# Two-layer transformer kernel on 8 cores: last attention rows ahead of the block-0 feed-forward, and slot fills spread between the maxima

## The chip, the cores and the metric

The kernel runs as one program on the 8 cores of one Trainium2 chip. Each core works for itself, with no exchange between cores. The time is device microseconds of the slowest core, from the start of an execution to its end. The "span" of a core is from its first to its last instruction, so it is a little shorter. Engines: PE is TensorE (matrix multiply, in program order), ACT is ScalarE, DVE is VectorE, POOL is GpSimd, and SP only issues transfers. Each engine runs its own list of instructions in order; they wait for each other by semaphores.

## The reference

The input `x` is 2 sequences of 1024 rows of 128 numbers. Two layers are computed, each as `x = x + attention(norm(x)) + feed_forward(norm(x))`.

- Layer 0's attention part has one head of 128: layer norm, q, k and v projections, unit length and rotation of q and k, gates that accumulate over the sequence, causal softmax over 1024 keys, output projection plus residual, then a layer norm and a gelu MLP of 512 (`m1`, `m2` below). Its feed-forward part has 128 to 512 (silu times linear), two layers of 512 to 512 with gelu, and one back to 128 (`z`, `h1`, `h2`, `y` below).
- Layer 1's attention part convolves each column over three neighbours (sequences of 256), projects, and runs a 16-head bf16 attention. Its feed-forward part starts with a 16-head float32 attention over 256-row sequences (in this kernel the two kinds of attention are the eight groups of the "ring"), then routes each row to 2 of 8 experts with 512 hidden units, and ends with a layer norm.

## The kernel before

**Work split.** Four cores share one sequence of 1024 rows. Every core does layer 0 for all 1024 rows, as two blocks of 512 rows (block 0 and 1), and of layer 1 only its own 256 query rows against all keys.

**Units.** A unit is a small piece of layer 0 named `(kind, block, part)`. Each engine has a function `unit` that runs its side: PE the matmuls, ACT or DVE what reads the result out of PSUM. `h2` and `m1` have four parts of a block, each 128 rows of hidden units by 512 columns; `mt` turns the normalised rows (four transposes), `y` and `m2` are the second layers (16 small matmuls each), `x2` is the norm ahead of the MLP (DVE statistics, POOL inverse root). The three later PSUM banks 5 to 7 go round among the units (`unit_banks`), and a unit's matmul waits for the reader of the bank's last content.

**Layer 0 attention rows.** Row tile `qt` (0 to 7) goes through: `scores(qt)` on PE (L902 ff.) into banks 0 and 1, `peak(qt)` on DVE (the maximum, L539), `exps_0(qt)` on ACT (L1365), transposes of the probabilities on PE into banks 2 and 3 (L928), a copy to `probs_t` on ACT (L1380), which has one buffer and so waits for the weighing of the tile before, the weighing on PE (L938) and `keep(qt)` on DVE (L548). The lists `BESIDE` and `TAIL` (L83 ff.) say which units stand between these steps, in the same order on PE, ACT and DVE. PE computes `scores(qt + 1)` ahead of the transposes of `qt`, and puts one list of units ahead of the transposes and one behind them.

**The passage to layer 1.** `keys_values(s)` (L941) turns the normalised rows of block `s` (L781), projects the keys of the float32 attention (L966 or L960) and its values (L969). For `s = 1` it also picks the core's own 256 rows with eight matmuls a tile (L954) and projects their queries (L963). DVE's `split_rest` (L575) splits keys and queries into three bf16 parts whose sum is exact enough, and `convolve` (L583) does the convolution of a block in three instructions. DVE's order is: split of keys 0, convolution 0, `m2` of block 1 with its norm, split of keys 1, split of queries, convolution 1.

**Slots.** The parts are spread over 20 "slots": 16 key slots (pair of heads by block) and 4 query slots (a group of four heads). `fill_slots` runs three matmuls (keys, L984) or six half ones (queries, L992) on PE, and ACT copies the result out (L1406 keys, one copy; L1412 queries, two). Fill `i` waits until slot `i - 2` is copied out; two PSUM banks alternate. `SLOTS` is the order of the 20.

**The ring.** For each of 8 groups, eight maxima are computed: PE's `peak_scores` (L1061, two matmuls of 512 columns into one of two pairs of banks) and DVE's reduction over 1024 (L627). POOL splits a group's eight maxima, PE turns them (L1068), DVE copies them, and SP sends them into the query slots (L1667). Then `key_scores` (L1083), exponentials (L1462) and sums (L1097) run in 64 steps, with the maxima of later groups between. `RING_START` is what goes ahead of the first key scores: 11 maxima, and the turn of group 0 behind the eighth. The first `key_scores` waits for all 20 slots and for the transfer of group 0's maxima. `FILLS[i]` says how many slot fills follow item `i` of `RING_START`. In the kernel before, one slot is filled inside the tail of layer 0, six behind the last `m2`, three behind `keys_values(1)`, and ten between the items of `RING_START`; the first maximum waits for the first query slot, the eleventh.

Of the kernel before, what the change touches and what calls it, by code (L numbers as in the profile page):

```python
# [31 lines left out]
KT = SEQ // P  # L32
# [22 lines left out]

FIRST_SLOTS = 7
SLOTS = [("k", 0, u) for u in range(FIRST_SLOTS)]
for _g in range(GROUPS):
    SLOTS += [("k", 1, 2 * _g), ("k", 1, 2 * _g + 1), ("q", 0, _g)] + [("k", 0, FIRST_SLOTS)] * (_g == 0)


AHEAD = 11
FILLS = (0, 0, 1, 0, 1, 0, 1, 4, 1, 1, 1, 0)
TWO_PEAKS = (0, 1, 3, 7, 12, 17, 22, 27)
# [10 lines left out]
def parts(kind, n, first=0, end=FC):  # L75
    return [(kind, n, k) for k in range(first, end)]
# [8 lines left out]
          ([("x2", 0, 0)] + parts("h1", 1, 3, 4), parts("h2", 1, 0, 1)), (parts("h2", 1, 1, 2), parts("h2", 1, 2, 3)),  # L85
          (parts("h2", 1, 3, 4) + [("mt", 0, 0)], parts("m1", 0)), ([("m2", 0, 0)], []))
TAIL = ([("x2", 1, 0), ("y", 1, 0)], [("mt", 1, 0)] + parts("m1", 1), [("m2", 1, 0)])
EARLY_BANKS, LATER_BANKS = range(2, 8), range(5, 8)
# [102 lines left out]
def build(nc, t, out):  # L191
    ctx = ExitStack()
    with ctx:
# [172 lines left out]
        def _(dve):  # L366
# [193 lines left out]
            peak(0)  # L560
            for qt in range(KT):
                divide(qt)
                if qt + 1 < KT:
                    peak(qt + 1)
                if qt:
                    keep(qt - 1)
                units(*BESIDE[qt][0])
                for step in beside.get(qt, ()):
                    step(1)
                units(*BESIDE[qt][1])  # L570
            keep(KT - 1)
            for u in TAIL[0]:
                unit(*u)

# [23 lines left out]


            split_rest(0, 0, "k_hi_kept", ps[:, 1, :], k_parts, blk(0), "k_parts_kept")  # L600
            convolve(0)
            for u in TAIL[2]:
                unit(*u)
            layer1_norm(1)
            split_rest(1, 1, "k_hi_kept", ps[:, 1, :], k_parts, blk(1), "k_parts_kept")
            split_rest(0, 0, "q_hi_kept", ps[:, 0, OWN:2 * OWN], q_parts, slice(0, OWN), "q_parts_kept")
            convolve(1)
# [168 lines left out]
        def _(pe):  # L776
# [135 lines left out]

            scores(0)
            for qt in range(KT):
                if qt == 0:
                    unit(*BESIDE[0][0][0])
                if qt + 1 < KT:
                    scores(qt + 1)
                for u in BESIDE[qt][0][qt == 0:]:
                    unit(*u)  # L920
                pe.wait_ge(S["exp_done"], qt + 1)
                if qt == 0:
                    for bank in (2, 3):
                        pe.wait_ge(S[TAKEN_OVER[bank][0]], TAKEN_OVER[bank][1])
                else:
                    pe.wait_ge(S["p_t_kept"], qt)
                for kt in range(qt + 1):
                    ins = nc.tensor.transpose(ps[:, 2 + kt // 4, tile(kt % 4)], probs[:, qt % 2, tile(kt)], ident)  # L928
                ins.then_inc(S["p_t_psum"], 1)
                for u in BESIDE[qt][1]:  # L930
                    unit(*u)
                pe.wait_ge(S["p_t_kept"], qt + 1)
                if qt:
                    pe.wait_ge(S["av_kept"], qt)
                else:
                    pe.wait_ge(S[TAKEN_OVER[4][0]], TAKEN_OVER[4][1])
                for kt in range(qt + 1):
                    ins = mm(ps[:, 4, 0:P], probs_t[:, tile(kt)], v_tok[:, tile(kt)], start=kt == 0, stop=kt == qt)  # L938
                ins.then_inc(S["av_ready"], 1)

            def keys_values(s):  # L941

                pe.wait_ge(landed["w1"], 16)
                pe.wait_ge(S["l_n"], s + 1)
                if s:
                    pe.wait_ge(S["m2_kept"], BLOCKS)
                turn((0, 7)[s], lambda j: stage[:, s, tile(j)]).then_inc(S["l_t_psum"], 1)
                if s:

                    pe.wait_ge(S["picked"], CHUNKS)  # L950
                    for i in range(OT):
                        for c in range(CHUNKS):
                            n = OT * c + i
                            ins = mm(ps[:, 0, tile(i)], stage[:, n // BT, tile(n % BT)], picked_ident[:, tile(c)],  # L954
                                     start=c == 0, stop=c == CHUNKS - 1)
                        if i == 0:

                            pe.wait_ge(S["l_t_kept"], 2)
                            pe.wait_ge(S["k_parts_kept"], 1)
                            mm(ps[:, 1, :], wcol("k"), x3_t[:, blk(1)], start=True, stop=True).then_inc(S["lk_ready"], 1)  # L960
                    ins.then_inc(S["own_psum"], 1)
                    pe.wait_ge(S["own_ready"], 1)
                    mm(ps[:, 0, OWN:2 * OWN], wcol("q"), x3_own, start=True, stop=True).then_inc(S["lq_ready"], 1)  # L963
                else:
                    pe.wait_ge(S["l_t_kept"], 1)
                    mm(ps[:, 1, :], wcol("k"), x3_t[:, blk(0)], start=True, stop=True).then_inc(S["lk_ready"], 1)  # L966
                    pe.wait_ge(S["av_kept"], KT)
                for j in range(BT):
                    ins = mm(ps[:, 4 + s, tile(j)], x3_t[:, tile(s * BT + j)], wcol("v"), start=True, stop=True)  # L969
                ins.then_inc(S["lv_ready"], 1)  # L970

            def fill_slots(first, end):
# [22 lines left out]

            for u in TAIL[0]:
                unit(*u)
            keys_values(0)
            for u in TAIL[1]:
                unit(*u)  # L1000
            fill_slots(0, 1)
            for u in TAIL[2]:
                unit(*u)
            fill_slots(1, FIRST_SLOTS)
            keys_values(1)


# [43 lines left out]
            def peak_scores(n):  # L1051

                g, a, _, h, qt = peak_of(n)
                if n % (2 * GH) == 0:
                    if a:
                        pe.wait_ge(slots_loaded[g % GROUPS], 16 * 2 * GH)
                    else:
                        pe.wait_ge(S["slots_kept"], SLOTS.index(("q", 0, g)) + 1)
                bank = ring_bank()
# [110 lines left out]
            pe.wait_ge(S["lv_kept"], 1)  # L1170
            fill_slots(FIRST_SLOTS, FIRST_SLOTS + 3)
            pe.wait_ge(S["q_parts_kept"], 1)
            def ring_work(kind, n):
# [4 lines left out]

            filled = FIRST_SLOTS + 3
            for i, item in enumerate(RING_START):  # L1180
# [55 lines left out]
        def _(act):  # L1236
# [130 lines left out]

            exps_0(0)
            for qt in range(KT):
                if qt == 1:  # L1370
                    decay_exp(1)
                    units(BESIDE[qt][0])
                if qt + 1 < KT:
                    exps_0(qt + 1)
                if qt != 1:
                    units(BESIDE[qt][0])
                act.wait_ge(S["p_t_psum"], qt + 1)
                if qt:
                    act.wait_ge(S["av_ready"], qt)
                fn(probs_t[:, 0:(qt + 1) * P], ps[:, 2:4, :].rearrange("p a b -> p (a b)")[:, 0:(qt + 1) * P],  # L1380
                   ACT.Copy).then_inc(S["p_t_kept"], 1)
                units(BESIDE[qt][1])

            def norm_turned(s):
# [30 lines left out]

            units(TAIL[0])
            norm_turned(0)
            first_keys(0)
            units(TAIL[1])
            values(0)  # L1420
            fill_slots(0, 1)

            fn(warm, eps0, ACT.Sqrt)
            fill_slots(1, 3)
            root(1, 2, "l_var")
            fill_slots(3, FIRST_SLOTS)
            norm_turned(1)
            first_keys(1)
            act.wait_ge(S["own_psum"], 1)
            fn(x3_own, ps[:, 0, 0:OWN], ACT.Copy).then_inc(S["own_ready"], 1)  # L1430
            act.wait_ge(S["lq_ready"], 1)
            fn(q_parts[:, 0, :], ps[:, 0, OWN:2 * OWN], ACT.Copy).then_inc(S["q_hi_kept"], 1)
            fn(warm, eps0, ACT.Exp)
            fill_slots(FIRST_SLOTS, FIRST_SLOTS + 3)
            values(1)
            fill_slots(FIRST_SLOTS + 3, len(SLOTS))

# [68 lines left out]
        def _(pool):  # L1506
# [38 lines left out]
            pool.wait_ge(S["h2_ready"], BLOCKS * FC)  # L1545
            g.memset(va[0], 1.0).then_inc(S["values_set"], 1)
            inverse_root(0, "l_var", 1, EPS0, "l_rs")
            inverse_root(1, "m_var", 2, EPS0, "m_rs")
            pool.wait_ge(S["av_ready"], KT)
# [214 lines left out]
```

## Time and profile before

| | us |
|---|---|
| median of 3 runs (lowest to highest) | 324.97 (324.12 to 343.66) |
| the profiled execution's time | 323.39 |
| its span, core 7, the slowest (of 319.1 to 321.6) | 321.6 |
| PE busy in it | 293.7 (91%) |
| DVE, ACT busy | 195.0, 201.9 |

How to read it: all rows of the trace are of core 7 unless they say another core, with times from the start of its span. The busy time of an engine is the sum of its instructions; PE's are pipelined, so a busy PE is not always at its peak. PEclk is the mean granted TensorE clock as a share of the full 2.4 GHz.

### The profile page before, as it was taken

The page shows a single profiled execution, that of the slowest core. Times are in us where ns is not written, and L with a number is a line of the kernel's source. Part 1 is how long each engine was busy: PE and PEld are TensorE (multiplying, and loading weights), DVE is VectorE, ACT ScalarE, POOL GpSimd, SP SyncE. Part 2 cuts the span into 40 slices and gives each one's busy share as a digit, 9 for nine tenths or more (in the row PEclk, how much of TensorE's full clock was granted, in tenths as well). Part 3 has the DMA queues.
Part 4 walks back from the last instruction along what each step waited for, and adds up shares of the span by engine and source line. Part 5 has one row for each costly group of instructions (what it writes and reads, how often), then busy time and mean ns, then how long its engine had stood idle before and what let it go on. Part 6 is the DMA issues. An engine that isn't in the chain of part 4 may idle for free.

```text
span 321.6 us, 4791 instructions; the slowest of 8 cores (319.1 to 321.6 us)
## 1 busy us (share of the span) xinstructions
PE 293.7 (91%) x1768; PEld 164.4 (51%) x1768; DVE 195.0 (61%) x358; ACT 201.9 (63%) x374; POOL 44.7 (14%) x83
## 2 busy tenths in 40 slices
PE   8999979978899999898977989999999989989993
PEld 3455534535445554785642435544434443448993
DVE  3868694996805402265467696588888996424214
ACT  2577975794346457206662775567677879985453
POOL 0092030000003204034020531011001102000000
PEclk9999998999999999999997999999999999999999
DMA  6983120000001200008000043100110000000000
GB/s 146 319 254 57 70 92 5 0 2 0 0 0 12 88 0 0 3 0 260 4 0 0 3 152 112 43 12 10 13 15 1 3 1 3 0 2 1 2 0 16
DMA packets 11367, 13.67 MB, mean 43 GB/s; under 512 B 5192, under 2 KB 8272, under 8 KB 10960
## 3 DMA queue, kind: packets, MB, share of 16 engines
q1 hardware_dynamic: 11344, 13.37, 14.7%
q8 instruction: 14, 0.23, 0.3%
q14 instruction: 9, 0.07, 0.1%
HBM read 12.86 MB, written 0.46 MB: 41 GB/s over the span
## 4 chain that ended last, share of the span: by engine, by line
PE 58%; ACT 17%; DVE 17%; issue 3%; POOL 3%; DMA 1%; ACTq 0%; DVEq 0%; POOLq 0%
PE ps L795 10%; PE ps L1061 8%; PE ps L1083 6%; PE ps L1097 6%; ACT qk L1462 5%; PE ps L1166 5%; PE ps L1218 4%; DVE neg_m L627 4%; PE ps L802 3%; PE ps L867 2%; PE ps L938 2%; PE ps L909 2%; PE ps L984 2%; DVE st L372 1%; DMA big<-in_L_attn_x 1%
## 5 line engine op out<-in xcount | busy, mean ns | idle before, releaser
L627 DVE TENSOR_REDUCE neg_m<-ps 128x1 f32<-128x1024 f32 x64 | 76.0, 1221 | 17.6 <-PE ps L1061 17.4
L1462 ACT ACTIVATE qk<-ps 128x512 f32<-128x512 f32 (+1 forms) x128 | 73.0, 600 | 17.6 <-PE ps L1083 17.0
L795 PE MATMUL ps<-we,wf 128*128 128x512 f32 x128 | 59.4, 610 | 2.7 <-ACT we L1267 2.7
L795 PEld LDWEIGHTS ps<-we,wf 128*128 128x128 f32 x128 | 23.9, 195 | 29.6 <-issue 28.6
L1083 PE MATMUL ps<-qslot,kslot 128*128 128x256 bf16 x128 | 24.4, 275 | 0.9 <-issue 0.9
L1083 PE MATMUL ps<-qk,kslot 128*128 128x256 bf16 x128 | 23.0, 275 | 0.4
L1061 PE MATMUL ps<-kslot,qslot 128*128 128x512 bf16 x64 | 19.6, 398 | 3.1 <-DVE neg_m L627 1.6
L1083 PEld LDWEIGHTS ps<-qslot,kslot 128*128 128x128 bf16 x128 | 10.2, 97 | 20.2 <-ACT qk L1462 8.4
L1097 PE MATMUL ps<-qk,wf 128*32 128x256 f32 x256 | 20.5, 391 | 0.0
L1497 ACT ACTIVATE qk<-ps,cols 128x256 f32<-128x256 f32 x32 | 12.8, 474 | 11.8 <-PE ps L1166 11.7
L1061 PE MATMUL ps<-kslot,qk 128*128 128x512 bf16 x64 | 19.1, 380 | 1.2 <-DVE neg_m L627 1.1
L788 PE MATMUL ps<-big,wf 128*128 128x512 f32 x32 | 15.3, 604 | 2.2 <-issue 1.9
L1406 ACT ACTIVATE kslot<-ps,cst 128x512 bf16<-128x512 f32 x16 | 10.7, 685 | 9.8 <-PE ps L984 9.7
L1166 PE MATMUL ps<-stage_t,we 128*128 128x256 f32 x64 | 16.4, 389 | 0.0
L539 DVE TENSOR_REDUCE nm<-ps 128x1 f32<-128x128 f32 (+7 forms) x8 | 6.1, 758 | 16.4 <-PE ps L911 16.3
L751 DVE SCALAR_TENSOR_TENSOR stage<-ps,gates,stage 128x128 f32<-128x128 f32 x14 | 4.3, 347 | 19.0 <-PE ps L1218 19.0
L1218 PEld LDWEIGHTS ps<-we,qk 128*128 128x128 f32 x128 | 15.3, 192 | 0.3
L1218 PE MATMUL ps<-we,qk 128*128 128x128 f32 x128 | 15.4, 275 | 0.0
L1083 PEld LDWEIGHTS ps<-qk,kslot 128*128 128x128 bf16 x128 | 9.7, 98 | 10.5 <-ACT qk L1462 5.1
L984 PE MATMUL ps<-big,we 128*128 128x512 bf16 x48 | 13.0, 396 | 1.0 <-ACT qslot L1412 0.6
L1365 ACT ACTIVATE qk<-ps,nm 128x128 f32<-128x128 f32 (+7 forms) x8 | 5.9, 741 | 12.0 <-DVE nm L539 12.0
L1576 POOL CAST m_split<-neg_m 128x8 bf16<-128x8 f32 x8 | 1.5, 190 | 83.5 <-DVE neg_m L627 83.5
(244 smaller groups left out, 482.9 us busy)
## 6 DMA issues: line engine op xcount, KB each, us to landing
we<-in_L_ffn_We SPq DMA_DIRECT2D x2, 1024.0 KB, 7.8
wf<-in_wf SPq DMA_DIRECT2D x1, 1280.0 KB, 18.1
rot<-in_rot SPq DMA_DIRECT2D x1, 1024.0 KB, 12.2
wf<-in_wf SPq DMA_DIRECT2D x1, 1024.0 KB, 14.7
w<-in_w SPq DMA_DIRECT2D x1, 960.0 KB, 9.6
we<-in_sel_k SPq DMA_DIRECT2D x1, 768.0 KB, 4.6
we<-in_sel_q SPq DMA_DIRECT2D x1, 768.0 KB, 4.8
w<-in_w SPq DMA_DIRECT2D x1, 580.0 KB, 16.3
```

Of the source, the lines that this page charges most:

```text
L627: v.tensor_reduce(neg_m[:, g % 2, at:at + 1], pair, AX.X, ALU.max, negate=True).then_inc(S["ring_free"], 1)
L788: ins = mm(ps[:, b, :], wf[:, WF[w] + fc * P:WF[w] + (fc + 1) * P], xn_t[:, blk(n)], start=True, stop=True)
L795: ins = mm(ps[:, bank, :], wf[:, at:at + P], src[:, blk(fc)], start=fc == 0, stop=fc == FC - 1)
L984: ins = mm(ps[:, bank, :], sel_k[:, at:at + P], k_parts[:, part, blk(s)], start=part == 0, stop=part == PARTS - 1)
L1061: ins = mm(ps[:, bank + f, :], qslot[a][:, own_slot(h), tile(qt)], kslot[a][:, h // 2, blk(f)], start=True, stop=True)
L1083: ins = mm(ps[:, score_bank(n), pair * OWN:(pair + 1) * OWN], kslot[a][:, h // 2, tile(s)], qslot[a][:, own_slot(h), :], start=True, stop= ...
L1097: ins = mm(ps[VW * i:VW * (i + 1), 7, 0:OWN], va[a][:, s, GH * (g % GROUPS) + i, :], probs_of(a, step, (i % 2) * 2 * OWN + (i // 2) * OWN, ...
L1166: ins = mm(ps[:, 2 * (e % 2) + half, m * OWN:(m + 1) * OWN], we1[:, at:at + P], o1_t, start=True, stop=True)
L1218: ins = mm(ps[:, bank, tile(j)], qk[:, e % 2, fc * OWN + j * P:fc * OWN + (j + 1) * P], we2[:, at:at + D], start=fc == 0, stop=fc == FC - 1)
L1406: ins = fn(kslot[0][:, u, blk(s)], ps[:, slot_bank(i), :], ACT.Identity, bias=cst[:, CST["ones"]:CST["ones"] + 1])
L1462: fn(probs_of(a, step, par * 2 * OWN, 2 * OWN), ps[:, score_bank(n), :], ACT.Exp, scale=HEAD_SCALE[a]).then_inc(S["probs_done"], 1)
L1497: fn(qk[:, e % 2, fc * OWN:(fc + 1) * OWN], ps[:, 2 * (e % 2) + fc // 2, (fc % 2) * OWN:(fc % 2 + 1) * OWN], ACT.Gelu, bias=col("be1", e * ...
```

## The change

- The last two rows of layer 0's attention are reordered. The loop runs over tiles 0 to 5 as before; then come the scores of 7, the turn of 6, the last h2 part of block 1, the turn of 7, the weighing of 6, `mt` of block 0 with one m1 part, and the weighing of 7. ACT copies row 6's turned probabilities ahead of row 7's exponentials.
- The rest of block 0's MLP follows (`m1` parts 1 to 3), then `y` of block 1, `mt` of block 1, `m2` of block 0, `m1` and `m2` of block 1. `keys_values(0)` now stands behind all of this.
- `keys_values(1)` does the own rows and the query projection ahead of block 1's keys. Between and behind them stand three slot fills: `("k", 0, 0)`, `("q", 0, 0)` and `("k", 1, 0)`. DVE splits the queries ahead of block 1's keys.
- The first maximum waits for these three slots, the fifth for five, and each later group of maxima for the slots of its own (`SLOTS_OF`). The other 17 fills stand behind the items of `RING_START`.
- ACT's table loads for the square root and the exponential are put at new places, and POOL does block 1's root ahead of block 0's last.

```diff
-FIRST_SLOTS = 7
-SLOTS = [("k", 0, u) for u in range(FIRST_SLOTS)]
-for _g in range(GROUPS):
-    SLOTS += [("k", 1, 2 * _g), ("k", 1, 2 * _g + 1), ("q", 0, _g)] + [("k", 0, FIRST_SLOTS)] * (_g == 0)
+FIRST_SLOTS = 3
+SLOTS = [("k", 0, 0), ("q", 0, 0), ("k", 1, 0), ("k", 0, 1), ("k", 1, 1)]
+for _g in range(1, GROUPS):
+    SLOTS += [("k", s, u) for u in (2 * _g, 2 * _g + 1) for s in range(2)] + [("q", 0, _g)]
+SLOTS_OF = [3, 10, 15, 20]
+FIRST_PAIRS = 5
-FILLS = (0, 0, 1, 0, 1, 0, 1, 4, 1, 1, 1, 0)
+FILLS = (1, 1, 1, 1, 1, 1, 1, 4, 1, 2, 1, 2)
-          (parts("h2", 1, 3, 4) + [("mt", 0, 0)], parts("m1", 0)), ([("m2", 0, 0)], []))
-TAIL = ([("x2", 1, 0), ("y", 1, 0)], [("mt", 1, 0)] + parts("m1", 1), [("m2", 1, 0)])
+          (parts("h2", 1, 3, 4), [("mt", 0, 0)] + parts("m1", 0, 0, 1)))
+TAIL = (parts("m1", 0, 1) + [("x2", 1, 0), ("y", 1, 0)], [("mt", 1, 0), ("m2", 0, 0)] + parts("m1", 1), [("m2", 1, 0)])
...
@@ VectorE
+            keep(KT - 2)
+            divide(KT - 1)
             keep(KT - 1)
-            for u in TAIL[0]:
-                unit(*u)
+            units(*TAIL[0], *TAIL[1])
...
+            units(*TAIL[2])
+            layer1_norm(1)
             split_rest(0, 0, "k_hi_kept", ps[:, 1, :], k_parts, blk(0), "k_parts_kept")
             convolve(0)
-            for u in TAIL[2]:
-                unit(*u)
-            layer1_norm(1)
+            split_rest(0, 0, "q_hi_kept", ps[:, 0, OWN:2 * OWN], q_parts, slice(0, OWN), "q_parts_kept")
             split_rest(1, 1, "k_hi_kept", ps[:, 1, :], k_parts, blk(1), "k_parts_kept")
-            split_rest(0, 0, "q_hi_kept", ps[:, 0, OWN:2 * OWN], q_parts, slice(0, OWN), "q_parts_kept")
             convolve(1)
@@ TensorE (turn_probs and weigh are the two halves of the old loop body)
+            scores(KT - 1)
+            turn_probs(KT - 2)
+            for u in BESIDE[KT - 2][0]:
+                unit(*u)
+            turn_probs(KT - 1)
+            weigh(KT - 2)
+            for u in BESIDE[KT - 2][1]:
+                unit(*u)
+            weigh(KT - 1)
...
                     ins.then_inc(S["own_psum"], 1)
+                    turn(7, lambda j: stage[:, 1, tile(j)]).then_inc(S["l_t_psum"], 1)
                     pe.wait_ge(S["own_ready"], 1)
                     mm(ps[:, 0, OWN:2 * OWN], wcol("q"), x3_own, start=True, stop=True).then_inc(S["lq_ready"], 1)
+                    pe.wait_ge(S["l_t_kept"], 2)
+                    pe.wait_ge(S["k_parts_kept"], 1)
+                    mm(ps[:, 1, :], wcol("k"), x3_t[:, blk(1)], start=True, stop=True).then_inc(S["lk_ready"], 1)
+                    fill_slots(0, 1)
...
                 ins.then_inc(S["lv_ready"], 1)
+                if s:
+                    fill_slots(1, FIRST_SLOTS)
...
-            for u in TAIL[0]:
-                unit(*u)
+            for units in TAIL:
+                for u in units:
+                    unit(*u)
             keys_values(0)
-            for u in TAIL[1]:
-                unit(*u)
-            fill_slots(0, 1)
-            for u in TAIL[2]:
-                unit(*u)
-            fill_slots(1, FIRST_SLOTS)
             keys_values(1)
...
-                        pe.wait_ge(S["slots_kept"], SLOTS.index(("q", 0, g)) + 1)
+                        pe.wait_ge(S["slots_kept"], SLOTS_OF[g])
+                if n == GH:
+                    pe.wait_ge(S["slots_kept"], FIRST_PAIRS)
...
-            fill_slots(FIRST_SLOTS, FIRST_SLOTS + 3)
-            pe.wait_ge(S["q_parts_kept"], 1)
...
-            filled = FIRST_SLOTS + 3
+            filled = FIRST_SLOTS
@@ ScalarE
+            probs_turned(KT - 2)
+            exps_0(KT - 1)
+            units(BESIDE[KT - 2][0])
+            probs_turned(KT - 1)
+            units(BESIDE[KT - 2][1])
...
-            units(TAIL[0])
+            for several in TAIL:
+                units(several)
+            fn(warm, eps0, ACT.Sqrt)
             norm_turned(0)
+            root(1, 2, "l_var")
             first_keys(0)
-            units(TAIL[1])
             values(0)
-            fill_slots(0, 1)
-
-            fn(warm, eps0, ACT.Sqrt)
-            fill_slots(1, 3)
-            root(1, 2, "l_var")
-            fill_slots(3, FIRST_SLOTS)
-            norm_turned(1)
-            first_keys(1)
             act.wait_ge(S["own_psum"], 1)
             fn(x3_own, ps[:, 0, 0:OWN], ACT.Copy).then_inc(S["own_ready"], 1)
+            norm_turned(1)
             act.wait_ge(S["lq_ready"], 1)
             fn(q_parts[:, 0, :], ps[:, 0, OWN:2 * OWN], ACT.Copy).then_inc(S["q_hi_kept"], 1)
+            first_keys(1)
+            fill_slots(0, FIRST_SLOTS)
+            values(1)
             fn(warm, eps0, ACT.Exp)
-            fill_slots(FIRST_SLOTS, FIRST_SLOTS + 3)
-            values(1)
-            fill_slots(FIRST_SLOTS + 3, len(SLOTS))
+            fill_slots(FIRST_SLOTS, len(SLOTS))
@@ GpSimd
+            inverse_root(1, "m_var", 2, EPS0, "m_rs")
             inverse_root(0, "l_var", 1, EPS0, "l_rs")
-            inverse_root(1, "m_var", 2, EPS0, "m_rs")
```

## Rows read from the trace of the kernel before

**Rows 1.** Spans of the cores: span and mean granted TensorE clock.
```profile
core 0: 319.6 us, clock 0.998
...
core 7: 321.6 us, clock 0.989
```
**Rows 2.** PE around row tile 7: timeline (first row), then chain of waits (start, length).
```profile
120.45 3.65 PE L795 MATMUL ps<-we,wf 128*128 128x512 f32 x8
...
129.66 1.56 PE ps L938 x14
...
135.71 1.03 ACT rot L1380
...
138.84 3.57 PE ps L802 x32
```
**Rows 3.** ScalarE in the timeline, 121 to 127 us (start, length).
```profile
121.97 1.11 ACT L1365 ACTIVATE qk<-ps,nm 128x1024 f32<-128x1024 f32 x1 [2.45 <-DVE nm L539]
...
123.20 1.28 ACT L1272 ACT_TABLE_LOAD   x1
...
124.49 0.69 ACT L1272 ACTIVATE we<-ps,cols 128x512 f32<-128x512 f32 x1
...
125.08 0.77 ACT L1275 ACTIVATE stage_t<-ps,cols 128x512 f32<-128x512 f32 x1
125.74 0.92 ACT L1380 ACTIVATE rot<-ps 128x896 f32<-128x896 f32 x1
```
**Rows 4.** VectorE in the timeline, block 1's last addition and norm.
```profile
155.41 0.69 DVE L463 TENSOR_TENSOR big<-big,ps 128x512 f32<-128x512 f32 x1 [5.96 <-PE ps L802]
...
158.00 1.11 DVE L380 TENSOR_SCALAR stage<-big,mv,rs 128x128 f32<-128x128 f32 x4
```
**Rows 5.** VectorE in the timeline, splits of keys and queries, convolution of block 1.
```profile
162.90 0.69 DVE L579 TENSOR_TENSOR stage<-ps,big 128x512 f32<-128x512 f32 x1 [3.79 <-ACT big L1392]
...
164.75 0.42 DVE L579 TENSOR_TENSOR stage<-ps,big 128x256 f32<-128x256 f32 x1
...
165.88 0.48 DVE L588 TENSOR_SCALAR big<-big,cols 128x512 f32<-128x512 f32 x1
...
167.19 0.75 DVE L592 SCALAR_TENSOR_TENSOR big<-big,cols 128x512 f32<-128x512 f32 x1
```
**Rows 6.** Slots and ring's start: timeline, chain (two short rows), reductions by line.
```profile
155.98 1.34 ACT L1406 ACTIVATE kslot<-ps,cst 128x512 bf16<-128x512 f32 x2 [2.06 <-PE ps L984]
...
159.24 1.33 ACT L1406 ACTIVATE kslot<-ps,cst 128x512 bf16<-128x512 f32 x2 [0.32 <-PE ps L984]
...
169.07 1.02 PE L1061 MATMUL ps<-kslot,qslot 128*128 128x512 bf16 x4 [1.38 <-ACT qslot L1412]
...
182.25 1.67 SPq L1667 DMA_DIRECT2D qslot<-m_t  x2
...
185.05 1.19 ACT L1412 ACTIVATE qslot<-ps 48x512 bf16<-48x512 f32 x2 [0.40 <-PE ps L992]
...
186.35 0.60 PE L1083 MATMUL ps<-qslot,kslot 128*128 128x256 bf16 x4 [0.90 <-issue]
...
177.21 0.65 PE ps L984 x3
...
185.02 0.43 PE ps L1061 x2
...
L627 DVE TENSOR_REDUCE neg_m<-ps x20: 1214/1216/1225, 169.7 to 199.9; 128x1 f32<-128x1024 f32 x20
```
**Rows 7.** Core 7's windows (granted clock third from the end); core 0's lines L1061, L1083 (ns; starts).
```profile
170.00:172.00 2.00, 1.11 (x4) 0.43 (x4) 2.00 (x2) 0.00 (x0) 0.00 (x0) 0.72 0.00 0
172.00:174.00 2.00, 2.00 (x7) 0.66 (x5) 1.28 (x2) 0.67 (x1) 0.00 (x0) 0.50 0.00 0
174.00:176.00 2.00, 1.90 (x8) 0.50 (x6) 1.81 (x2) 0.62 (x2) 0.00 (x0) 0.93 0.00 0
...
L1061 PE MATMUL ps<-kslot,qslot x64: 376/379/390, 168.2 to 217.4; 128*128 128x512 bf16 x64
...
L1083 PE MATMUL ps<-qslot,kslot x128: 269/273/283, 184.4 to 243.2; 128*128 128x256 bf16 x128
```

More of the change, by code:

```diff
@@ L560, in _ @@
             peak(0)
-            for qt in range(KT):
+            for qt in range(KT - 1):
                 divide(qt)
-                if qt + 1 < KT:
-                    peak(qt + 1)
+                peak(qt + 1)
                 if qt:
@@ L911, in scores, with turn_probs @@
                 mm(ps[:, qt // 4, m:m + P], ident_b[:, :], mask_b[:, :], start=False, stop=True).then_inc(S["s_ready"], 1)
[L913 to L919, printed above, removed]
-                    unit(*u)
+            def turn_probs(qt):
                 pe.wait_ge(S["exp_done"], qt + 1)
@@ L929, in _, with weigh @@
                 ins.then_inc(S["p_t_psum"], 1)
-                for u in BESIDE[qt][1]:
-                    unit(*u)
+            def weigh(qt):
                 pe.wait_ge(S["p_t_kept"], qt + 1)
@@ L939, in _ @@
                 ins.then_inc(S["av_ready"], 1)
+            scores(0)
+            for qt in range(KT - 2):
+                if qt == 0:
+                    unit(*BESIDE[0][0][0])
+                scores(qt + 1)
+                for u in BESIDE[qt][0][qt == 0:]:
+                    unit(*u)
+                turn_probs(qt)
+                for u in BESIDE[qt][1]:
+                    unit(*u)
+                weigh(qt)
+            scores(KT - 1)
[5 more added lines that the diff above has]
+            for u in BESIDE[KT - 2][1]:
+                unit(*u)
+            weigh(KT - 1)
             def keys_values(s):
@@ L946, in keys_values @@
                     pe.wait_ge(S["m2_kept"], BLOCKS)
-                turn((0, 7)[s], lambda j: stage[:, s, tile(j)]).then_inc(S["l_t_psum"], 1)
-                if s:
+                if s == 0:
+                    turn(0, lambda j: stage[:, 0, tile(j)]).then_inc(S["l_t_psum"], 1)
+                    pe.wait_ge(S["l_t_kept"], 1)
+                    mm(ps[:, 1, :], wcol("k"), x3_t[:, blk(0)], start=True, stop=True).then_inc(S["lk_ready"], 1)
+                    pe.wait_ge(S["av_kept"], KT)
+                else:
                     pe.wait_ge(S["picked"], CHUNKS)
@@ L994, in fill_slots @@
                     ins.then_inc(S["slots_ready"], 1)
-            for u in TAIL[0]:
-                unit(*u)
+            for units in TAIL:
+                for u in units:
+                    unit(*u)
             keys_values(0)
-            for u in TAIL[1]:
-                unit(*u)
-            fill_slots(0, 1)
-            for u in TAIL[2]:
-                unit(*u)
-            fill_slots(1, FIRST_SLOTS)
             keys_values(1)
@@ L1366, in exps_0, with probs_turned @@
                    bias=nm[:, qt % 2:qt % 2 + 1], accum_out=sm[:, qt % 2:qt % 2 + 1]).then_inc(S["exp_done"], 1)
[L1368 to L1376, printed above, removed]
+            def probs_turned(qt):
                 act.wait_ge(S["p_t_psum"], qt + 1)
@@ L1381, in _ @@
                    ACT.Copy).then_inc(S["p_t_kept"], 1)
-                units(BESIDE[qt][1])
+            exps_0(0)
+            for qt in range(KT - 2):
+                if qt == 1:
+                    decay_exp(1)
+                    units(BESIDE[qt][0])
+                exps_0(qt + 1)
+                if qt != 1:
+                    units(BESIDE[qt][0])
+                probs_turned(qt)
+                units(BESIDE[qt][1])
+            probs_turned(KT - 2)
[3 more added lines that the diff above has]
+            units(BESIDE[KT - 2][1])
             def norm_turned(s):
```

8 lines of the change are left out of this document (removed).

## The prediction

> **What bounds the kernel now.** I read the spans of the cores first: core 7, the slowest, is the one profiled, 2.0 us over core 0 [rows 1]. The profiled execution took 323.39 us with a span of 321.6, and is 1.58 us under the median of the runs shown, 324.97. All sums are made on core 7's trace and then taken off both.
>
> Then the chain of waits from 118 us on. Up to the first maxima of the second attention it is a hand-over from one engine to the next: TensorE (PE) is the base, and it breaks off wherever PE waits for ScalarE or VectorE: at the probabilities of row tile 7, at both turned norms, at the slots. In the timeline I looked for four marks. PE is free of row 7's scores at 120.45 [rows 2]. Block 1's last addition starts at 155.41, as soon as the last `m2` has ended, and its normalised rows are done at 159.11 [rows 4]. The first maximum's matmuls start at 169.07. The first key scores (L1083) start at 186.35, 0.11 us after the last slot copy (185.05 + 1.19 = 186.24), while the transfer of the turned maxima was issued at 182.25 [rows 6]: the slots were last, not that transfer. From there on the chain runs through the ring, in which nothing depends on when it began. So the change is worth what it moves the start of L1083.
>
> **The change, part by part.** (a) PE from 120.45 to the end of the last `m2`. No matmul is added or removed; block 0's turn, keys and values and one slot fill, which stood inside this stretch, move behind it. Streaming costs: an h2 unit 3.43 (eight records of 512 columns, which end at 3.65 with the drain), the m1 units of a block the same, as they are eight records of the same shape; a record of 128 columns 0.1115 (14 in 1.56, 32 in 3.57) [rows 2]. That makes turns of seven and eight tiles 0.8 and 0.89, weighing of rows 6 and 7 1.56 and 1.79, a y or m2 unit 3.57, an mt 0.45. Sum in the new order: 0.8 + 3.43 + 0.89 + 1.56 + 0.45 + 3.43 (m1, in two pieces) + 1.79 + 3.57 + 0.45 + 3.57 + 3.43 + 3.57 = 26.94.
> The stalls in it. Row 6 is turned at once, 120.5 to 121.3, as its exponentials were long done. ScalarE copies it (0.92) until 122.4, loads the Exp table (1.28, like L1272's load) and does row 7's exponentials (1.11 and a short read of the sum) until 125.0 [rows 3]. PE ends the h2 unit at 124.75 and waits 0.25. Turn 7 ends at 125.9, weighing 6 at 127.45, mt at 127.95. ScalarE's next are load and gelu of h2 (1.28 + 0.69) until 127.0, then row 7's copy, which has one buffer and so waits for weighing 6, 127.6 to 128.6 (1.03 [rows 2]), then the turned norm (0.77 [rows 3]) until 129.45. PE stands from 127.95 to 129.5: 1.5 us, a new stall in the place of the one ahead of weighing 7. The last m1 gelu ends 0.9 after its matmul with nothing on PE to cover it (the slot fill did before), so block 1's `m2` waits 1.0. The end: 120.5 + 26.94 + 0.25 + 1.5 + 1.0 + 0.3 for drains = 150.5, against 155.35. The norm that mt of block 1 needs is no stall: row 7 is kept at 132.7, statistics, POOL's root and the norm take until 136.9, and PE comes there at 138.3.
> (b) From there to the first maximum. From the addition to normalised rows it takes 3.7 [rows 4]: 150.55 to 154.25. PE does block 0's turn, keys and values inside this. Then VectorE sets the pace: split of block 0's keys 1.85, convolution 2.06, split of the queries 1.2, split of block 1's keys 1.85 (both splits 2.98 from start to start of the next step, the convolution 165.88 to 167.94) [rows 5]. PE's and ScalarE's parts end ahead of each: 16 picking records (1.78), copy and projection of the queries (1.3) are there at 157.9 where VectorE comes at 158.2, and block 1's keys at 159.3 where it comes at 159.4. So the last split ends at 161.25, the third slot's fill at 162.1, its copy at 162.85, and the first maximum starts at 162.9, 6.2 earlier than 169.07. The second convolution ends at 163.3, where the first scores arrive at 163.5: no slack and no cost.
> (c) The ring's start now holds 17 slots instead of 10. ScalarE: 14 key copies of 0.67 (1.34 for two) and 3 query pairs of 1.19 [rows 6] make 13.0, from 165.0 on, as block 1's values (some 0.6) and an Exp load with its trial activation (1.5) stand ahead. PE: 17 fills of 0.65, 11 maxima of 0.43 [rows 6] and a turn: 16.0. VectorE: 11 reductions of 1.2 [rows 6]: 13. Three engines are nearly full, so bounds first. From below, ScalarE without a gap: last copy at 178.0. From above, no overlap at all: a key fill and its copy 0.81 + 0.69 + 0.1 = 1.6, a query one 2.1, in all 28.7, less 0.8 for the first fill: 192.9. Stepped through in order: fills 3 and 4 under the first two maxima, then one fill per maximum, where PE waits now for a reduction, now for a copy; maximum 7 at 170.7; four fills in a row, each waiting for the copy two before it, until 174.3; VectorE's eighth reduction ends at 173.0 and POOL's split some 1.3 later, so the turn is at 174.4; then fills and maxima 8 to 10 at ScalarE's pace, the last query copies 180.4 to 181.6. That is 0.21 us of idle per slot above the lower end. The nearest row is the run of slots before the maxima: copies started at 155.98 and, four later, at 159.24, with 2.7 of copying between, so 0.15 of idle each [rows 6]. I take 181.6, near that row. L1083 starts at 181.75, 4.6 earlier. The transfer of the maxima, issued at about 175.0, landed before within 186.35 - 182.25 = 4.1, so at 179.1 at the latest: covered by 2.5. Of the 6.2 won up to the first maximum, 1.6 go back into the longer start of the ring.
> (d) SP's loads behind the last slot move with it; those behind the y unit go out 4 us earlier, under m1 and m2 as before. POOL's two roots change places, since in the old order one would wait for what waits for the other; no cost. ScalarE's four table loads stay four.
> Profiled: 323.39 - 4.6 = 318.8. Median: 324.97 - 4.6 = 320.4 us.
>
> **A clock that fell.** Core 7's granted clock was 0.50 from 172 to 174 us, the lower level (1.2 GHz), and between the levels in the windows to both sides, together some 3.4 us at the lower one, after PE had stood waiting around the first maximum; core 0's matmuls there kept their 390 ns at most [rows 7]. Core 0 went from first maximum to first key scores in 184.4 - 168.2 = 16.2, core 7 in 17.25: the fall cost 1.05. My steps have none, so 1.05 of the 4.6 is the fall's absence, and a core like core 0 gains 3.55; core 7, which reached the ring 0.9 late, stays the slowest.
> The Trainium skill (TensorE: Matmul & The Clock Gate, Part 1: The HAM clock gate) says that the array falls to half rate after idling and must work again to leave it. By that rule the stalls of 1.0 and 0.85 in PE's queue ahead of the new first maximum could bring the fall back; the sum by it is that of rival 2.
>
> **Rivals.** 1. The fills and copies don't overlap (slower). Place: the 17 fills between maxima. A maximum stands in PE's queue ahead of each fill and waits for a reduction, ScalarE starves, and its late copy holds a later fill. Price: ScalarE's idle time per slot; from (186.24 - 178.0) / 17 = 0.48 on nothing is won, above it the kernel is slower; at 0.6 the median is 327, with no overlap 331.6. For it: before, ten slots took from 169.07 to 186.24, 1.7 each [rows 6]. Against: the order there gave ScalarE ten slots for eleven maxima, so the maxima set their pace, and the banks alternate.
> 2. The clock falls on some core in the ring's start, for those 3.4 us. PE works 16 of 18.8 us there, so it costs 1.4: 321.8. About the same comes out, 321.4, if the median's runs before had no such fall to lose.
> 3. The change doesn't do what it says: row 7's copy, the turned norm and VectorE's full queue each lose about another microsecond, and the key scores move by 2 or less: 323.
> 4. Better than my steps: ScalarE at 0.05 idle per slot, L1083 at 179.0: 317.6.
>
> **How the numbers follow.** My steps 0.52; rival 1 0.07, under half of it above 2%; rival 2 0.15; rival 3 0.13; rival 4 0.13. The likeliest is 320.4. The range leaves out most of rival 1 and the better half of rival 4: 317.5 to 323.2. 2% is 6.5 us, about what a measurement of this kernel can tell from no change. Faster by that needs L1083 before 179.9, so 0.1 idle per slot: 0.07. Slower by that: 0.03. Within: 0.90.
>
> **What would show it.** Right: the last `m2` ending near 150.5; PE standing about 1.5 ahead of the first m1 matmul; the first maximum 6 earlier; 18 to 19 us from it to the first key scores; these held by ScalarE's last slot copy, not by the transfer, and 4 to 5 earlier; the stretch after them as long as before. Wrong: reductions held by VectorE's convolution, over 21 us from first maximum to key scores, the lower clock in the ring on most cores, or a later part that changes by over 0.5.

## The result, and the profile after

The changed kernel takes 323.21 us (median of 18 runs, beside 324.94 for the kernel before in as many): ratio 0.9957, 95% interval 0.9944 to 0.9969. All ratios leave out executions in which one die lagged far behind the other at a lower clock (3 of the changed kernel's 18, of 324.4 to 340.8 us). By the ratio the change gives 1.4 us, where 4.6 were forecast; the median lies 0.01 above the forecast's range. The profiled execution took 322.56 us, with a span of 320.8.

Spans of three cores of it (span and mean granted clock); [rows 1] are their counterpart:

```profile
core 0: 320.8 us, clock 0.971
...
core 5: 319.7 us, clock 0.987
...
core 7: 316.9 us, clock 0.994
```

The slowest core, 0, isn't the one to read the change from: its whole die had a lower clock in three stretches (below). Core 7 had a full clock from 31 us on, so its timeline shows the schedule itself. First row tile 7 and the MLP behind it; [rows 3] answer to the ACT rows:

```profile
126.09 0.60 PE L782 MATMUL ps<-cst,stage 128*128 128x128 f32 x4
126.35 1.02 ACT L1385 ACTIVATE rot<-ps 128x1024 f32<-128x1024 f32 x1 [0.81 <-PE ps L932]
...
127.27 0.77 ACT L1288 ACTIVATE stage_t<-ps,cols 128x512 f32<-128x512 f32 x1
128.19 1.10 PE L868 MATMUL ps<-stage_t,w 128*128 128x512 f32 x2 [1.50 <-ACT stage_t L1288]
...
145.53 3.81 PE L803 MATMUL ps<-w,qk 128*128 128x128 f32 x32 [0.87 <-ACT qk L1292]
...
149.38 0.69 DVE L465 TENSOR_TENSOR big<-big,ps 128x512 f32<-128x512 f32 x1 [3.37 <-PE ps L803]
```

The last number in brackets is the idle time ahead of the instruction and what ended it. PE stands 1.50 ahead of the first m1 part and 0.87 ahead of the last `m2`, where the forecast had 1.5 and 1.0. The part that was wrong follows, from the last addition to the first key scores; [rows 4 to 6] are rows of before:

```profile
155.31 0.75 DVE L592 SCALAR_TENSOR_TENSOR big<-big,cols 128x511 f32<-128x511 f32 x1
155.39 3.51 POOL L1567 MEMSET big<- 128x4096 bf16 x1 [10.60 <-DVE big L590]
...
156.91 0.42 DVE L581 TENSOR_TENSOR stage<-ps,big 128x256 f32<-128x256 f32 x1
...
157.37 1.68 DVE L582 CAST big<-stage 128x256 bf16<-128x256 f32 x1
...
159.66 0.82 PE L1010 MATMUL ps<-big,we 128*128 128x256 bf16 x6 [0.66 <-DVE big L583]
...
161.44 0.81 PE L1002 MATMUL ps<-big,we 128*128 128x512 bf16 x3 [0.97 <-DVE big L583]
...
163.12 0.59 PE L1076 MATMUL ps<-kslot,qslot 128*128 128x512 bf16 x2 [0.87 <-ACT kslot L1426]
...
180.43 1.20 ACT L1432 ACTIVATE qslot<-ps 48x512 bf16<-48x512 f32 x2
...
181.72 0.60 PE L1098 MATMUL ps<-qslot,kslot 128*128 128x256 bf16 x4 [1.33 <-issue]
```

To see: the cast in the split of the queries took 1.68 us on 256 columns, where the one on 512 columns takes 0.43. GpSimd's fill of a value buffer (MEMSET) runs from 155.39 to 158.90, and the cast ends 0.15 after it. PE then waits for the split ahead of both slots. The first key scores start 0.09 after the last slot copy, as forecast.

In the kernel before (core 7) the same fill lay elsewhere, and the same cast took 0.29:

```profile
147.91 0.75 DVE L590 SCALAR_TENSOR_TENSOR big<-big,cols 128x511 f32<-128x511 f32 x1
148.00 3.51 POOL L1551 MEMSET big<- 128x4096 bf16 x1 [4.98 <-DVE big L588]
...
148.70 0.75 DVE L592 SCALAR_TENSOR_TENSOR big<-big,cols 128x511 f32<-128x511 f32 x1
...
165.21 0.29 DVE L580 CAST big<-stage 128x256 bf16<-128x256 f32 x1
```

The four stages, between five marks: the start of row 7's last score matmul (L911 before, L912 after), of the last `m2`'s addition, of the first maximum, of the first key scores, and the end of the span. "Full clock" means that PEclk was 1.00 in the stage.

| stage, us | before | forecast | after, full clock |
|---|---|---|---|
| row 7's scores to last addition | 35.0 | 30.1 | 30.3 |
| to first maximum | 13.7 | 12.35 | 13.7 |
| to first key scores | 16.2 (17.3 on core 7) | 18.85 | 18.6 (20.3 on core 5) |
| to the end | 135.2 | 135.2 | 135.2 (137.8 on cores 0 to 3) |

So a core with a full clock gains 2.2 us (unrounded, the stages sum to 200.09 before and 197.86 after). The forecast for such a core was 3.55, and 4.6 only for core 7 of before with the fall of its clock. That core 7's first key scores start at 181.72, where the forecast had 181.75, is luck: in this execution core 7 reached the first mark at 119.08 and not at 120.39, 1.3 us earlier, which hides the cast's loss.

The cores in brackets show the clock. Windows of core 0 of the changed kernel, each line a stretch of 2 us with the busy time of PE first and PEclk third from the end:

```profile
30.00:32.00 2.00, 2.00 (x5) 0.84 (x4) 1.97 (x6) 2.00 (x5) 0.00 (x0) 0.81 1.00 17
...
150.00:152.00 2.00, 1.31 (x10) 1.04 (x9) 1.33 (x5) 0.60 (x1) 0.00 (x0) 0.81 0.00 0
...
304.00:306.00 2.00, 2.00 (x17) 2.00 (x17) 0.00 (x0) 0.84 (x2) 0.00 (x0) 0.81 0.00 0
```

and of core 5:

```profile
162.00:164.00 2.00, 0.81 (x3) 0.22 (x3) 1.93 (x4) 1.40 (x4) 1.07 (x1) 1.00 0.00 0
164.00:166.00 2.00, 1.76 (x5) 0.71 (x6) 1.12 (x2) 1.97 (x4) 0.73 (x1) 0.57 0.00 0
166.00:168.00 2.00, 2.00 (x7) 0.73 (x6) 1.09 (x2) 0.78 (x2) 0.00 (x0) 0.57 0.00 0
```

These are two things. The first: 0.81 is granted to all four cores of die 0 at once, at about 24 to 40, 145 to 160 and 296 to 312 us. The last stretch costs 2.6 us (137.8 against 135.2), the middle one 0.7 (31.0 against 30.3 in the first stage). In all 18 executions no core of die 0 had a mean clock above 0.974, and none of its spans was under 320.0, where die 1's were at most 319.8: on this chip the slowest core was one of die 0 each time. The second: a fall to half (0.50, seen here as 0.57 over a window) hits a single core after PE had 0.81 us of work in 2 us; it costs 1.7 in the ring's start, against 1.1 before (17.27 against 16.18). Core 6 had as little work there (0.81 and 0.84 in its windows from 160 and 162 us) and kept its full clock.

### The profile page after: what moved, and what is told of

Same layout as the page of the kernel before. It is cut to its first block, busy times and chain, and to the rows that moved or that the text cites. A ratio compares the mean times of both kernels' runs of the same rounds, so it can differ in the third digit from the quotient of the medians.

```text
span 320.8 us, 4778 instructions; the slowest of 8 cores (316.9 to 320.8 us)
## 1 busy us (share of the span) xinstructions
PE 295.2 (92%) x1754; PEld 168.2 (52%) x1768; DVE 195.7 (61%) x358; ACT 202.6 (63%) x374; POOL 44.7 (14%) x83
## 4 chain that ended last, share of the span: by engine, by line
PE 58%; DVE 20%; ACT 13%; issue 4%; POOL 3%; DMA 1%; ACTq 0%; DVEq 0%; POOLq 0%
PE ps L796 9%; PE ps L1076 7%; PE ps L1098 6%; PE ps L1112 6%; ACT qk L1478 5%; PE ps L1181 5%; PE ps L1231 5%; PE ps L803 4%; DVE neg_m L628 3%; PE ps L1002 3%; PE ps L868 2%; PE ps L910 2%; DVE big L498 2%; DVE big L511 2%; PE ps L932 2%
## 5 line engine op out<-in xcount | busy, mean ns | idle before, releaser
L1076 PE MATMUL ps<-kslot,qk 128*128 128x512 bf16 x58 | 17.8, 380 | 1.7 <-DVE neg_m L628 1.1
L1076 PE MATMUL ps<-kslot,qslot 128*128 128x512 bf16 x57 | 17.4, 380 | 1.4 <-ACT kslot L1426 0.9
L1181 PE MATMUL ps<-stage_t,we 128*128 128x256 f32 x64 | 17.8, 415 | 0.0
L1231 PEld LDWEIGHTS ps<-we,qk 128*128 128x128 f32 x128 | 16.6, 205 | 0.4
L1231 PE MATMUL ps<-we,qk 128*128 128x128 f32 x128 | 16.7, 289 | 0.0
L1181 PEld LDWEIGHTS ps<-stage_t,we 128*128 128x128 f32 x64 | 12.1, 205 | 2.4 <-issue 0.4
```

The lines of the kernel that those rows point to most:

```text
L1076: ins = mm(ps[:, bank + f, :], qslot[a][:, own_slot(h), tile(qt)], kslot[a][:, h // 2, blk(f)], start=True, stop=True)
L1181: ins = mm(ps[:, 2 * (e % 2) + half, m * OWN:(m + 1) * OWN], we1[:, at:at + P], o1_t, start=True, stop=True)
L1231: ins = mm(ps[:, bank, tile(j)], qk[:, e % 2, fc * OWN + j * P:fc * OWN + (j + 1) * P], we2[:, at:at + D], start=fc == 0, stop=fc == FC - 1)
```

## The experiments

Ratios are to the kernel before, in runs beside them on the same chip. The two kernels again, `memset_late` and `memset_exp` ran on one chip (A), `late_again`, `before_collide`, `late_slots7` and `late_mt_early` on another (B). The kernel before took 322.6 us on A and 322.5 on B, and 324.94 in the runs of the result.

### The two kernels again

No edit. Are the stretches at 0.81 the change's or the chip's?

> The kernel before as it is, as a kernel of this set, to see the granted clocks of its runs. Theory C (the stretches at 0.81 of the clock that one die shows in the changed kernel around 24 to 40, 145 to 160 and 296 to 312 us belong to the chip and the program's load, not to the change): the same die shows them here as well, at least the first and the last, and the span of its cores is 322 to 323 instead of 319.8. Rival D (the change itself brings the lower clock, by a PE that is busier around 145): clocks of 0.99 and above on all cores in all runs, spans near 320, time 321.8 to 323.4. Ratio 1.000 by both.

> The changed kernel as it is, once more, as the base of this set. Both theories: ratio to the kernel before about 0.996. In its trace: 30.3 us from row 7's scores to the last m2's addition on a core with a full clock, 13.7 from there to the first maximum, 18.6 on to the first key scores, 135.2 to the end (137.8 on a die whose clock is at 0.81 around 296 to 312 us).

Measured: ratio 1.0003 (0.9988 to 1.0018) for the kernel before, 0.9957 (0.9941 to 0.9974) for the changed one, 321.37 us against 322.59. In the profile of before, cores 0 and 1 had 0.81 from about 27 to 42 us and all of die 1 from 25 to 31, cores 6 and 7 again around 300; in the changed kernel's, only die 1 had it, around 25 to 30, 144 to 150 and, on cores 4 and 5, 296 to 302. Neither theory holds as written. The lower level is granted to both kernels, against D; but it is short and moves between dies, and the spans of before were 319.4 to 321.1, as D had it, and not the 322 to 323 of C. The stretch at 144 to 150 is in no profile of the kernel before, and costs the changed kernel 0.4 to 0.5 in the first stage on die 1 (30.7 to 30.8 instead of 30.3). It is in every profile of the new tail on this chip and in the one of the result, so it comes with the change; that it comes because PE is busier there is argued, not shown, as on chip B no profile had a stretch at 0.81 at all. For the runs of the result the clocks of before are known for one execution alone, without such a stretch. Its other executions took 0.7 us more and upwards, so they may have had some, and how much of 323.21 the 0.81 stretches add against before stays open.

Stages of the changed kernel's profile on cores 1 to 3: 30.3, 13.7, 18.6, 135.2, as on core 7 above. Cores 0 and 6 fell to half clock in the ring's start: 20.3. Over its executions the median span of the cores of die 0 is 317.5 against 319.7 beside it, 2.2 less, and of die 1, which had the stretches at 0.81 in the profile, 318.3 against 320.0, 1.7 less. The mean of the slowest core is 319.5 against 320.8, 1.3 less. It was a core of die 1 in most executions of both kernels. The dearer fall (1.7 against 1.1) and the new stretch (0.4 to 0.5) together come near the difference to 2.2 (an estimate from these rows).

### GpSimd's fill out of the way

```diff
             pool.wait_ge(S["av_ready"], KT)
-            pool.wait_ge(S["conv_scaled"], 1)
+            pool.wait_ge(S["conv_scaled"], 2)
             g.memset(va[1], 1.0).then_inc(S["values_set"], 1)
```

> The changed kernel with GpSimd's 3.5 us fill of the second attention's value buffer behind the second convolution's first step instead of the first's. Theory P (VectorE's cast of the query split, 1.68 us instead of 0.29, is held by that fill, and holds the third slot and the first maximum): the cast takes 0.29 again, last addition to first maximum falls from 13.7 to 12.3 us, and the first key scores and the end come 1.4 us earlier: ratio to the kernel before 0.9915. Rival Q (the cast is long for another reason, or something else sets the third slot): cast still over 1 us, or 13.7 unchanged, ratio 0.996.

Measured: 318.83 us, ratio 0.9878 (0.9856 to 0.99). The timeline of core 0:

```profile
157.69 0.29 DVE L582 CAST big<-stage 128x256 bf16<-128x256 f32 x1
...
160.85 3.51 POOL L1567 MEMSET big<- 128x4096 bf16 x1 [15.72 <-DVE big L590]
...
162.15 0.59 PE L1076 MATMUL ps<-kslot,qslot 128*128 128x512 bf16 x2 [0.87 <-ACT kslot L1426]
...
180.75 0.60 PE L1098 MATMUL ps<-qslot,kslot 128*128 128x256 bf16 x4 [1.33 <-issue]
```

The cast is back at 0.29, and last addition to first maximum takes 12.45 on every core (forecast: 12.35). Theory P holds, Q falls. But the time fell by 2.5, not by 1.4. All eight cores took 18.6 from first maximum to first key scores: none fell to half clock there. Between the last addition and the first maximum PE now waits 1.3 less, and the slowest core no longer pays 1.7. The median core's span, 316.2, is 1.6 below that of `after_again`; the rest of the 2.5 is the slowest core's. The stretch at 0.81 around 145 us stayed on die 1 (30.8 in the first stage).

> memset_late again, as the base for these. Ratio to the kernel before 0.988; whether its gain over the changed kernel was 2.5 us because no core fell to half clock in the ring's start, or by chance: theory F expects no core at half clock around 163 to 168 in this profile either, the rival one or two of eight.

Measured, on chip B: 318.34 us, ratio 0.9873 (0.9854 to 0.9892), again 18.6 on all eight cores. Theory F holds, and not by these two profiles alone: without a fall a core of this kernel ends between about 315.5 and 317.0 (the first mark at 119.0 to 120.4 us and 196.6 for the rest), a fall would add 1.7, and all 32 spans of the four executions of `late_again` lie between 315.4 and 316.8.

### The exponential table earlier

```diff
             values(0)
+            fn(warm, eps0, ACT.Exp)
             act.wait_ge(S["own_psum"], 1)
...
             values(1)
-            fn(warm, eps0, ACT.Exp)
             fill_slots(FIRST_SLOTS, len(SLOTS))
```

> As memset_late, and ScalarE's load of the exponential table moved from behind the second block's values to behind the first block's, into a wait of 2.1 us. If ScalarE's start behind the load (its fourth slot copy waited 0.5 us for it) sets the ring's start, first maximum to first key scores falls from 18.6 to about 18.1: 0.5 us under memset_late, ratio 0.990. If PE sets the pace there (its maxima and fills stand without a gap for 7 us), no difference to memset_late beyond 0.2 us.

Measured, as an addition to `memset_late`: 319.48 us, ratio 0.9893 (0.9873 to 0.9914), and 18.6 in the ring's start as without the edit: nothing won (the interval of `memset_late` overlaps this one). The timeline of core 1:

```profile
162.41 0.59 PE L1076 MATMUL ps<-kslot,qslot 128*128 128x512 bf16 x2 [0.87 <-ACT kslot L1426]
...
168.88 0.59 PE L1076 MATMUL ps<-kslot,qslot 128*128 128x512 bf16 x2
```

These are the first and the seventh maximum. PE sets the pace between them, 1.08 per maximum and fill (0.43 + 0.65), without a gap; ScalarE's late start is made up behind it. The forecast's picture of a ring start bound by ScalarE is right only for its second half.

### The collision made in the kernel before

```diff
-            pool.wait_ge(S["conv_scaled"], 1)
+            pool.wait_ge(S["q_hi_kept"], 1)
             g.memset(va[1], 1.0).then_inc(S["values_set"], 1)
```

> The kernel before, with GpSimd's 3.5 us fill of the value buffer released by ScalarE's copy of the query projection instead of by the first convolution, so that it starts right ahead of VectorE's cast in the query split. Theory P (such a fill holds this cast to its end): the cast, 0.29 us before, takes some 3.2 us, the query slot and the first maximum come 2.8 to 3.1 us later (last addition to first maximum 16.6 instead of 13.7), ratio to the kernel before 1.009. Rival Q (the cast was long in the changed kernel for another reason): cast 0.29, 13.7, ratio 1.000.

Measured: 325.67 us, ratio 1.0099 (1.008 to 1.0118). The timeline of core 2:

```profile
163.34 0.42 DVE L579 TENSOR_TENSOR stage<-ps,big 128x256 f32<-128x256 f32 x1
163.42 3.51 POOL L1551 MEMSET big<- 128x4096 bf16 x1 [21.81 <-ACT big L1432]
...
163.79 3.29 DVE L580 CAST big<-stage 128x256 bf16<-128x256 f32 x1
...
167.69 0.82 PE L992 MATMUL ps<-big,we 128*128 128x256 bf16 x6 [2.62 <-DVE big L581]
```

The cast ends 0.15 after the fill again, and takes 3.29. The first instruction, a subtraction that reads PSUM, runs beside the fill at its usual 0.42. The stage grew by 2.2 to 2.7, a little less than expected, and all eight cores fell to half clock in the ring's start (16.7 to 17.7 instead of 16.2). So the cause is shown from both sides: with the collision taken away the stage gives the time back, with the collision put in it costs it.

### The slots as before

`memset_late` with the order of slots and the fills of the kernel before, where the first query slot is the tenth and the first maximum waits for ten:

```diff
-FIRST_SLOTS = 3
-SLOTS = [("k", 0, 0), ("q", 0, 0), ("k", 1, 0), ("k", 0, 1), ("k", 1, 1)]
...
+FIRST_SLOTS = 7
+SLOTS = [("k", 0, u) for u in range(FIRST_SLOTS)]
...
-FILLS = (1, 1, 1, 1, 1, 1, 1, 4, 1, 2, 1, 2)
+FILLS = (0, 0, 1, 0, 1, 0, 1, 4, 1, 1, 1, 0)
...
+            fill_slots(FIRST_SLOTS, FIRST_SLOTS + 3)
+            filled = FIRST_SLOTS + 3
```

> memset_late with the slots as in the kernel before: its order of slots, ten ahead of the first maximum and ten between the maxima. By my steps the spread pays: seven more fills at 0.65 each, of which PE's waits of 2 us cover a part, put the first maximum 3 to 4.5 us later (last addition to first maximum 15.5 to 17), the ring's start falls from 18.6 to 16.2, so 1 to 2 us slower than memset_late: ratio to the kernel before 0.991 to 0.994. Rival R (the spread pays nothing, since what it takes off ahead of the ring comes back in the ring's start): the two sum to 31.1 as in memset_late, ratio 0.988.

Measured: 324.57 us, ratio 1.0064 (1.0045 to 1.0083), 6.2 slower than `late_again` beside it; expected were 1 to 2. The last addition to the first maximum takes 19.6 instead of 12.45, the ring's start 16.7 to 17.7. The timeline of core 3 shows why:

```profile
161.14 1.33 ACT L1427 ACTIVATE kslot<-ps,cst 128x512 bf16<-128x512 f32 x2 [0.27 <-PE ps L1002]
162.74 1.33 ACT L1427 ACTIVATE kslot<-ps,cst 128x512 bf16<-128x512 f32 x2 [0.27 <-PE ps L1002]
...
164.58 1.28 ACT L1452 ACT_TABLE_LOAD   x1
...
166.71 0.83 PE L1010 MATMUL ps<-big,we 128*128 128x256 bf16 x6 [1.73 <-ACT kslot L1427]
```

Without maxima between, two fills and copies come every 1.6 us: each fill waits for a copy and each copy for a fill (ScalarE 0.27 before each pair), so a slot costs 0.8 and not PE's 0.65. And the table load stands between the key copies and the query slot, where PE waits 1.73 for it. Seven slots at 0.8 and the load's 1.5 are the 7.1. All eight cores fell to half clock; core 0's windows:

```profile
166.00:168.00 2.00, 0.83 (x6) 0.51 (x6) 0.00 (x0) 1.65 (x5) 0.00 (x0) 1.00 0.00 0
168.00:170.00 2.00, 1.01 (x3) 0.43 (x4) 0.00 (x0) 0.92 (x2) 0.00 (x0) 0.57 0.00 0
170.00:172.00 2.00, 1.53 (x5) 0.28 (x3) 1.94 (x2) 0.00 (x0) 0.00 (x0) 0.50 0.00 0
```

Rival R falls too, and the forecast for this run missed the hand-over and the load. The spread is the part of the change without which the new order of the tail would lose: block 0's key split stood ahead of block 1's `m2`, and let the old kernel fill six slots while block 1's norm was made; now it comes behind that norm.

### mt ahead of row 7's turn

`memset_late`, with the wait of 1.5 us attacked:

```diff
-          (parts("h2", 1, 3, 4), [("mt", 0, 0)] + parts("m1", 0, 0, 1)))
+          (parts("h2", 1, 3, 4) + [("mt", 0, 0)], parts("m1", 0, 0, 1)))
```

> memset_late with mt of block 0 ahead of the turn of row 7 on PE, and its copy ahead of row 7's on ScalarE. If PE's 1.5 us wait ahead of the first m1 part is worth its length, row 7's scores to the last addition falls from 30.3 to 28.9, everything after moves with it, 1.4 us under memset_late: ratio to the kernel before 0.983 to 0.984. Rival S (a busier PE brings a longer stretch at 0.81 of the clock around 145 us, or a fall to half in the ring's start): on the cores concerned 0.5 to 1.7 of it come back, ratio 0.986 to 0.988.

Measured: 316.96 us, ratio 0.983 (0.981 to 0.9849). The timeline of core 0:

```profile
125.48 1.73 PE L932 MATMUL ps<-big,rot 128*128 128x128 f32 x14
...
126.27 0.77 ACT L1288 ACTIVATE stage_t<-ps,cols 128x512 f32<-128x512 f32 x1
127.18 1.10 PE L868 MATMUL ps<-stage_t,w 128*128 128x512 f32 x2
127.30 1.02 ACT L1385 ACTIVATE rot<-ps 128x1024 f32<-128x1024 f32 x1 [0.26 <-PE ps L932]
```

The m1 part follows the weighing with no wait; the first stage is 28.8 on all cores (expected 28.9), 18.6 and 135.2 after it, no stretch at 0.81 and no fall in the ring. Rival S isn't seen, but its longer stretch at 0.81 isn't put to the test: this was chip B, where no profile had one. This version beats both kernels: 5.6 us under the kernel before.

## Why the prediction was wrong

- **Step (a), the tail of layer 0: right.** 30.3 against 30.1, and both new waits were seen at their place (1.50 and 0.87 against 1.5 and 1.0). `late_mt_early` shows that the first was worth its length.
- **Step (b), last addition to first maximum: this step failed.** It let VectorE run through three splits and a convolution at the durations of [rows 5], 12.35 in all. It took 13.7, because GpSimd's fill, released by the first step of the first convolution, now fell onto the cast of the query split: 1.68 instead of 0.29. In the kernel before the order was convolution, then a wait for `m2`, so the same fill lay beside two steps of the convolution, which kept their 0.75. The working of (d) looked at GpSimd's roots and left out its fills. With the fill moved the stage took 12.45.
- **Step (c), the ring's start: right in length** (18.6 against 18.85), and the last slot copy released the key scores. Its price for the slots came out too: 2.4 more than before on a core with a full clock, where the forecast makes it 2.65. Only the reason was half wrong: PE paces its first half.
- **The base.** The sum was taken off core 7 of before, whose fall of clock made up 1.05 of the 4.6. The text said so, and took the fall's absence for likeliest. It wasn't absent: one of eight cores had it in the changed kernel's first profile and two in its second, as one and two in those of before, and with a PE nearly full behind it, it costs 1.7 (rival 2 said 1.4).
- **The clock of a die.** No term and no rival had the stretches at 0.81. In the changed kernel's first profile they cost die 0's cores 3.3 (0.7 and 2.6), more than a fall in the ring, and made one of them the slowest.
- **The sum.** -4.6, + 1.05 (no fall to lose), + 1.35 (the cast), + 0.2 (tail), - 0.25 (ring) = -2.25 for a core with a full clock; measured -2.2 in both sets. On chip A the slowest core loses the 0.6 by which a fall is dearer and the 0.4 to 0.5 of the new stretch at 0.81: -1.2, measured -1.3 in the span. In the runs of the result the slowest core was set by the 0.81 on die 0, and the 1.4 measured there can't be added up, as the clocks of before are not known.
- **The rest of the trace** kept its 135.2, as said, where the clock was full. On die 0 of the first profile it took 2.6 more, over the 0.5 that the forecast had named as a sign of being wrong.

The likeliest case was given 0.52, rival 2 0.15 and rival 3 (three small losses) 0.13; what happened was rival 2 on one or two cores, one loss of 1.35 that no rival named, and the 0.81 that no rival named either. That the total came near rival 3's 323 is chance: its three small losses didn't occur.

## What to carry to other kernels

When instructions are moved on one engine, list what each semaphore on the way releases on the others, fills and constants included, and lay those beside the new neighbours; a step that nobody waits for can still hold one that everybody waits for. Take the base of a forecast from a core with a full clock, and ask which cores set the metric: a maximum over eight takes the one with the bad luck. A wait of PE can cost twice, where a fall of the clock follows: in `memset_late` 1.3 us less waiting gave 2.5 on the slowest core.

## What the runs showed of the hardware

- A GpSimd fill of SBUF (3.51 us, writes only) holds a VectorE cast from SBUF to SBUF until it ends: 1.68 us in the changed kernel (1.20 on cores 0 to 3 of its first profile, which came to the cast later) and 3.29 in `before_collide`, for one of 0.29, always ending 0.15 us or less after the fill. Subtractions that read PSUM (0.42) and the three-operand steps of the convolution (0.75) ran beside it at their usual length.
  The Trainium skill (SBUF — State Buffer, Who interferes with whom) states the rule: VectorE's copy and cast can run in a mode with two ports, of which one pair is shared with GpSimd, and the later of the two waits for the whole instruction of the first. The traces agree in every collision: the cast came second and ended with the fill.
- The fall to half clock in the ring's start goes with the waits of PE ahead of it. Where the last addition to the first maximum took 15.9 to 19.6 us (`before_collide`, `late_slots7`) all eight cores had it; where it took 13.7 (the two kernels as given, four profiles) one or two of eight; where it took 12.45 (four profiles) none. Why one core falls and its neighbour with the same waits doesn't is open. In layer 0 the fall comes between 45 and 52 us in every profile, on one to five cores, with the same code in both kernels.
- 0.81 of the clock was granted for some 3 to 16 us around the same three places of the program, mostly to a whole die, sometimes to two cores of one (cores 6 and 7 of `before_again` near 300 us). The kernel before had it at the first and the last place, the changed one at all three; the most lost in one was 2.6 us. On chip B no profile had it. What decides that a die gets it isn't settled by these runs.
  The Trainium skill (TensorE: Matmul & The Clock Gate, Part 1: The HAM clock gate) tells of a limit on peak current that takes a die to 13/16 of the clock, 0.81, once three of its cores work densely, and keeps it there while they do. The level agrees with the traces here. Its length doesn't: core 0 of the changed kernel is back at 1.00 from 40 to 44 us with PE busy for all 4 us, and here the traces decide.
